# First pass of a four-layer graph network: stage order, one PSUM bank, and the copy of the turned h1 rows on another engine

### Which function is being tuned?

```python
def _sage_conv(h, src, dst, Wl, bl, Wr, n_nodes):
    msg = h[src]
    agg = segment_sum(msg, dst, num_segments=n_nodes)
    deg = segment_sum(ones, dst, num_segments=n_nodes)
    agg = agg / maximum(deg, 1.0)[:, None]
    return agg @ Wl + bl + h @ Wr
...
x = _layernorm(x + relu(sage(relu(sage(x)))))          # layer 0
x = _layernorm(x + _L1_gnn_ref(x, ...))                # attention
x = _layernorm(x + _L2_gnn_ref(x, ...))                # graph convolution
x = _layernorm(x + _L3_gnn_ref(x, edge_attr_16, ...))  # with edge features
```

### What does the change do?

The five stage lists of `first_pass` are reordered on PE, ACT and DVE. The copy of the turned h1 rows from bank 7 goes from VectorE to ScalarE, at distance 2 in place of 3, and its store from distance 4 to 3. `scale_x1` and `scale_y2` go from distance 2 to 3. `turn_d` writes bank 5, which `mul_a` and `join` also use, in place of bank 6, and the waits for the banks follow.

```diff
-                    ("n", 4, store(k.tab[0], H1R, h1r, h1_out)), ("n", 4, store(k.tab[2], X2R, x2, x2_out)),
+                    ("n", 3, store(k.tab[0], H1R, h1r, h1_out)), ("n", 4, store(k.tab[2], X2R, x2, x2_out)),
...
                 def mul_h1(g, h, b):
-                    clear(g, 1, (xdt, "e", 1, 1), (h2t, "n", 1, 0))
+                    clear(g, 1, (h2t, "n", 1, 0))
...
                 def mul_h2(g, h, b):
-                    clear(g, 1, (xdt, "e", 1, 1), (h2t, "n", 1, 0))
+                    clear(g, 1, (h2t, "n", 1, 0))
...
                 def turn_d(g, h, b):
                     pe.wait_ge(own_arrived[b], (h + 1) * 32)
-                    clear(g, 1, (h2t, "n", 1, 0), (xdt, "e", 1, 0))
-                    turn_e(B[6], XD[b], d_turned)
+                    clear(g, 1, (joined, "e", 2, 0), (xdt, "e", 1, 0))
+                    turn_e(B[5], XD[b], d_turned)
 
                 def mul_a(g, h, b):
                     pe.wait_ge(summed, g + 1)
-                    clear(g, 2, (joined, "e", 2, 0))
+                    clear(g, 2, (xdt, "e", 1, 1), (joined, "e", 2, 0))
...
-                run(pe, ("e", 1, turn_d), ("n", 1, turn_x), ("n", 2, mul_mix), ("n", 2, turn_h1), ("e", 1, turn_s),
-                    ("n", 1, mul_h1), ("e", 2, rank), ("n", 1, mul_h2), ("e", 1, mul_b), ("e", 2, mul_a))
+                run(pe, ("n", 1, turn_x), ("n", 2, turn_h1), ("e", 1, turn_d), ("e", 2, rank), ("n", 1, mul_h1),
+                    ("e", 1, turn_s), ("n", 2, mul_mix), ("n", 1, mul_h2), ("e", 1, mul_b), ("e", 2, mul_a))
...
+                def take_h1(g, h, b):
+                    need(act, *gone(h1_out, h, b))
+                    act.wait_ge(h1_turned, g + 1)
+                    nc.scalar.activation(H1R[b][:, :], B[7][:, :], ACT.Copy).then_inc(h1r, 1)
...
-                copy_d = on(XDT, B[6], d_turned, xdt, ACT.Copy, [b_mul])
-                run(act, ("e", 4, relu_h), ("n", 4, spread(sp3, y3, tile_of(Y3))),
-                    ("n", 2, relu_h2), ("n", 3, spread(sp2, y2, tile_of(Y2))), ("e", 1, copy_d),
-                    ("n", 1, copy_x),
-                    ("n", 2, spread(sp1, mixed, lambda b, j: B[2 + j // 2][:, (j % 2) * 2 * D:(j % 2) * 2 * D + D])),
-                    ("n", 1, relu_h1))
+                copy_d = on(XDT, B[5], d_turned, xdt, ACT.Copy, [b_mul])
+                run(act, ("n", 2, relu_h2), ("n", 1, copy_x), ("n", 4, spread(sp3, y3, tile_of(Y3))), ("e", 1, copy_d),
+                    ("n", 1, relu_h1), ("n", 2, take_h1), ("e", 4, relu_h), ("n", 3, spread(sp2, y2, tile_of(Y2))),
+                    ("n", 2, spread(sp1, mixed, lambda b, j: B[2 + j // 2][:, (j % 2) * 2 * D:(j % 2) * 2 * D + D])))
...
-                def take_h1(g, h, b):
-                    need(dve, *gone(h1_out, h, b))
-                    dve.wait_ge(h1_turned, g + 1)
-                    v.tensor_copy(H1R[b][:, :], B[7][:, :]).then_inc(h1r, 1)
...
-                run(dve, ("e", 3, join), ("n", 2, add_y), ("n", 3, take_h1), ("n", 3, scale_x2),
-                    ("n", 4, scale_x3), ("n", 3, add_y3), ("e", 1, total), ("n", 2, scale_x1),
-                    ("e", 2, match), ("n", 2, scale_y2), ("e", 1, add_bias))
+                run(dve, ("n", 3, scale_x1), ("n", 3, scale_y2), ("n", 2, add_y), ("e", 3, join), ("e", 1, total), ("n", 4, scale_x3), ("e", 2, match), ("n", 3, scale_x2), ("n", 3, add_y3),
+                    ("e", 1, add_bias))
```

### Where does the old version spend its time?

How to read it: one execution, slowest core, us unless ns; L and a number is a source line. 1 busy time by engine, 2 the same in 40 slices (tenths; PEclk the granted TensorE clock), 3 DMA queues, 4 the chain that set the end, 5 groups by cost and what they waited for, 6 DMA issues and landing times. The chain is left out here.

```text
span 2922.2 us, 61506 instructions
## 1 busy us (share of the span) xinstructions
PE 2287.9 (78%) x12592; PEld 1690.7 (58%) x12592; DVE 2067.2 (71%) x5247; ACT 1753.3 (60%) x6849; POOL 1700.4 (58%) x1751
## 2 busy tenths in 40 slices
PE   1588888888887575599960799997888868888886
PEld 1266666666665565465540577776666645565654
DVE  6699999999999688789988555553777743333333
ACT  0378888888887476655530466765777734434443
POOL 1266666666674777577731122224666637777776
PEclk9599999999999799799985799998999978888888
DMA  1067777777776677655530367775666632222221
GB/s 34 24 207 238 239 240 241 240 239 238 237 239 226 169 202 196 168 138 146 145 83 0 102 203 212 206 204 162 198 205 200 207 81 68 70 70 71 71 71 53
DMA packets 579218, 463.37 MB, mean 159 GB/s; under 512 B 103985, under 2 KB 469416, under 8 KB 579130
## 3 DMA queue, kind: packets, MB, share of 16 engines
q1 hardware_dynamic: 534792, 374.84, 41.9%
q0 software_dynamic: 43904, 87.26, 11.6%
q10 hardware_dynamic: 462, 0.60, 0.1%
HBM read 233.63 MB, written 231.21 MB: 159 GB/s over the span
## 5 line engine op out<-in xcount | busy, mean ns | idle before, releaser
L961 POOL DMA_INDIRECT dn_XS<-x,dn_ends x196 | 194.8, 994 | 236.5 <-PE dn_bank L1061 146.9
L839 POOL DMA_INDIRECT gi_XS<-tab,gi_src_now x196 | 207.0, 1056 | 102.2 <-issue 59.0
L821 POOL DMA_INDIRECT gc_XS<-tab,gc_src_now x196 | 202.4, 1033 | 102.1 <-PE gc_bank L758 60.7
L961 POOL DMA_INDIRECT dn_XD<-x,dn_ends x196 | 223.2, 1139 | 60.2 <-issue 60.2
L2048 POOL DMA_INDIRECT out<-gi_OUT,gi_now x196 | 209.9, 1071 | 59.7 <-issue 58.8
L1040 PE MATMUL dn_bank<-pair_mix,dn_YT 128*128 128x256 f32 x784 | 194.8, 391 | 49.5 <-DVE dn_YT L1142 49.1
L876 ACT ACTIVATE dn_sp_square<-dn_Y 128x128 f32<-128x128 f32 x784 | 230.0, 296 | 1.6 <-DVE dn_Y L1163 1.3
L821 POOL DMA_INDIRECT s_XS<-tab,s_src_now x196 | 190.9, 974 | 56.3 <-issue 45.1
L821 POOL DMA_INDIRECT ga_XS<-tab,ga_src_now x196 | 186.1, 950 | 63.8 <-issue 54.5
L856 DVE TENSOR_TENSOR_SCAN gi_AG<-same,gi_AG,gi_MS 128x512 f32<-128x512 f32 (+1 forms) x48 | 61.7, 1285 | 198.9 <-ACT gi_MS L2145 198.9
L1040 PEld LDWEIGHTS dn_bank<-pair_mix,dn_YT 128*128 128x128 f32 x784 | 141.4, 190 | 86.7 <-issue 40.8
(11 more groups left out here) (403 smaller groups left out, 7839.0 us busy)
## 6 DMA issues: line engine op xcount, KB each, us to landing
dn_X<-x SPq DMA_DIRECT2D x98, 256.0 KB
tab<-dn_X1R SPq DMA_DIRECT2D x98, 256.0 KB, 3.3
tab<-dn_H1R SPq DMA_DIRECT2D x98, 256.0 KB, 3.4
tab<-dn_X2R SPq DMA_DIRECT2D x98, 256.0 KB, 3.7
tab<-dn_X3R SPq DMA_DIRECT2D x98, 256.0 KB
x_own<-dn_XD SPq DMA_DIRECT2D x98, 128.0 KB
tab<-dn_HR SPq DMA_DIRECT2D x98, 128.0 KB
s_XD<-tab SPq DMA_DIRECT2D x49, 256.0 KB
```

What stands on the lines that cost most here:

```text
L821: pool.indirect_dma_start(self.bufs[b][:, j * T:(j + 1) * T], None, self.table, bass.IndirectOffsetOnAxis(ap=self.now[b][:, j:j + 1], axis ...
L839: pool.indirect_dma_start(self.bufs[b][:, j * T:(j + 1) * T], None, self.table, bass.IndirectOffsetOnAxis(ap=self.now[b][:, j:j + 1], axis ...
L961: pool.indirect_dma_start(buf[b][:, j * T:(j + 1) * T], None, x, bass.IndirectOffsetOnAxis(ap=ends[b][:, j, which:which + 1], axis=0)).the ...
```

### What were the times without the change?

| what | us |
| --- | --- |
| time, median of 3 runs | 2929.96 |
| profiled execution, its own time | 2923.9 |
| profiled execution, span | 2922.2 |
| PE busy over the span | 2287.9 (78%) |
| DVE busy over the span | 2067.2 (71%) |
| ACT busy over the span | 1753.3 (60%) |
| POOL busy over the span | 1700.4 (58%) |

### What happened to the run time?

The edit cost 11.5% of the run time.

| what | before | after |
| --- | --- | --- |
| time, median, us | 2927.82 (4 runs) | 3261.05 (4 runs, 3256.95 to 3269.15) |
| profiled execution's span, us | 2922.2 | 3256.7 |
| last small VectorE product of the first pass starts, us from the span's start | 953.70 | 1289.03 |
| mean granted TensorE clock over the span | 0.915 | 0.861 |

The ratio is 1.1151, with a 95% interval of 1.1126 to 1.1176: 333 us slower. The first pass ends 335.3 us later, and the span is 334.5 us longer, so the loss lies in the first pass alone.

The account below looks back on a forecast made before the run. The prediction took a chain through one first-pass step as the bound: 3.3 + 2.4 + 3.3 + 2.0 us, less 0.1, is 10.9 us. Losing 2.7 us in 97 steps, 262 us, gives 3190 us, range 3125 to 3250.

Parts of the forecast that it names:

- the chain: First pass, one step: VectorE to join, TensorE to mul_h1, ScalarE to root, VectorE to next scale_x1; 10.9 us a step.
- the clock: TensorE, busy about 65% of a step: a falling clock would add to 2 us of chain matmuls; no size given.
- relief of VectorE by 0.68 us: First pass, VectorE: losing the 0.68 us copy would give about 7.5 us a step only if engine work were the limit.
- term for overlaps: Sum of one first-pass step: about 0.1 us taken off 11.0 us for overlaps, leaving 10.9 us.
- The copy as a link of 0.68 us on ScalarE: take_h1 in ScalarE's part of the step, after relu_h1: counted at 0.68 us within that part's 3.3 us.
- The other side: If join came early enough that turn_d never waits, ScalarE sets about 7.5 us a step, near 2865 us; faster 0.05.

### Why was the prediction wrong: the chain held, the clock was left out of the sum?

The forecast was 3190 us, with a range of 3125 to 3250, and the kernel took 3261.05 us. The change made it 333 us slower (ratio 1.1151, 1.1126 to 1.1176), because the transpose `turn_d` now shares PSUM bank 5 with a product that `join` reads. `join` runs fourth on VectorE in the same step, and behind `turn_d` stands nearly everything else. That closes a chain through all engines of 10.4 us a step at TensorE's full clock, and TensorE's clock falls while it waits, which makes it 11.8 us; before, a step took 8.2 us. Two runs show the cause from two sides: with `join` first in VectorE's list and nothing else altered the kernel took 2891.55 us, and with `turn_d` alone back in bank 6, and the waits for the banks with it, it took 2972.08 us, against 3261.05 us with the whole change and 2925.12 us before.

Point by point:

- **Direction and mechanism: right.** The prediction said that relief of VectorE by 0.68 us would not count and that the chain from `scale_x1` over `join`, `turn_d`, `rank`, `mul_h1`, ScalarE's list and back would set the step. One step of the changed kernel's trace follows that chain link by link, and no engine is busy for more than 54 of 73 us.
- **Sum of the chain at the full clock: 10.9 us forecast, 10.42 measured.** The parts are VectorE up to `join`, TensorE up to `mul_h1`, ScalarE up to its root, and VectorE again. With 20 more transposes a step on TensorE, which keep its clock at 1.00, they are 3.21, 2.14, 3.09 and 1.98 us, where 3.3, 2.4, 3.3 and 2.0 were forecast, less 0.1 for overlaps. That term for overlaps is the second mis-sized one, in the other direction. Added durations of whole stages overstate a chain, because the next one on the same engine starts before the last has ended: at the full clock `rank` starts 0.25 us after `turn_d`, which lasts 0.41, and `mul_h1` 0.76 us after `rank`, which lasts 0.93. The copy was also taken at 0.68 us, as on VectorE, and takes 0.59 on ScalarE. The prediction gives the rows of the groups as its source for 0.76, 1.13, 0.93 and 1.02 us. Those rows hold single instructions (419, 342, 353 and 594 ns); the stages as wholes, 0.76, 1.12, 0.93 and 1.02 us, stand in the order of time of the kernel before, and this reading was sound.
- **TensorE's clock: the step that failed.** The prediction said that a falling clock "would add to the 2 us of matmuls in the chain", and left it out of the sum; the upper end of its range left room for 60 us, 0.6 us a step, for everything. It was worth 1.34 us a step: `mul_h1`'s matmuls took 1011 ns in place of 592, `rank`'s 514 in place of 353, and the granted clock was 0.79 in the mean and 0.50 while these ran. With 20 extra transposes a step in the waiting time, which bring it back to 1.00, the kernel took 3138.48 us, 123 us less. With the overlaps, which went the other way, the error is 1.34 - 0.48 = 0.86 us a step, about 83 us in 97 steps. The time missed the 3190 us by 71 us and the range's end of 3250 by 11. Without the second error, a sum that left out the clock would have been near 3143 us (3190 - 0.48 x 97): the one error hid part of the other.
- **The copy as a link of 0.68 us on ScalarE: wrong in effect.** With the copy put back on VectorE alone, in its idle time, the kernel took 3274.20 us, no less. Behind TensorE the chain forks: ScalarE's branch and VectorE's own (`total`, `scale_x3`, `match`) end within 0.1 us of each other, 3.09 and 2.99 us after `mul_h1` in the mean. ScalarE's became 0.48 us shorter, and the next stage started only 0.27 us sooner, because VectorE's branch then ended last. Slower matmuls on TensorE (0.26 us) and a slower `add_y` (0.10 us) used that up; why they were slower stays open. The prediction followed only one of the two branches.
- **The other side: 2865 us if `turn_d` never waited.** With `join` first in VectorE's list it waits only 0.6 us and the kernel took 2891.55 us, 1.1% faster than before. The direction of this bound was right, and about half of its 65 us came: a step took 7.8 us, not 7.5.

On the clock, this case's rows say: where TensorE was busy for 63.55 of 73 us it was granted 1.00 (the level of 2.4 GHz), and in the changed kernel, where it stood still 3.2 us at a time ahead of `turn_d`, 0.79 in the mean and 0.50, the lower level of 1.2 GHz, in the 3.9 us right behind one such pause. The matmuls there ran at nearly half speed (`mul_h1` 1011 ns against 592), and `mul_h2`, later in the step, at full speed (592). The Trainium skill, on the page "TensorE: Matmul & The Clock Gate", in Part 1 on the clock gate, says that the throttled state is the default and activity releases it. The trace agrees: with 20 transposes in the pause the granted clock was 1.00, the same matmuls ran at full speed (593 and 353 ns), and the other three parts of the chain were unchanged.

### What carries over to other kernels?

When a change moves a PSUM tile to another bank, follow the wait that it brings through every engine's list and see whether it closes a circle within one step; the length of that circle, not the busiest engine, is then the step. Look for every branch of the circle before you price a link of it, since two branches that end together hide each other. If the circle leaves TensorE idle for some microseconds at a time (3.2 us here; with pauses of 0.6 us, `join` being first, the clock stayed at 1.00), price the matmuls just behind the pause at the lower clock, and put that into the sum, not into a remark.

### What was not expected of the hardware?

More work on TensorE made the kernel faster: 20 transposes of about 0.12 us each (2.35 us) in a pause of over 3 us took 1.34 us off a step (3138.48 us in place of 3261.05), because the clock went from 0.79 to 1.00. The penalty also sat where it costs most: the pause came right ahead of `turn_d`, `rank` and `mul_h1`, which are in the chain, while `mul_h2`, later in the step, kept its 592 ns.
